# Attention in a hybrid layer: values ahead of q and k, and ScalarE's splits inside the heads

**Trace summary.** The page is one execution under the profiler, slowest core; times in us unless marked ns, Lnnn a source line. Parts: engine busy times, 40 slices in busy tenths (PEclk is TensorE's granted clock), DMA queues, the critical chain, the costliest instruction groups (busy, mean ns, idle before and its releaser), DMA issues. The chain is left out here.

```text
span 1707.5 us, 24285 instructions
## 1 busy us (share of the span) xinstructions
PE 1432.5 (84%) x7556; PEld 743.0 (44%) x7581; DVE 1075.8 (63%) x1818; ACT 733.5 (43%) x1170; POOL 683.1 (40%) x476
## 2 busy tenths in 40 slices
PE   5888988988866599959988887888888878998995
PEld 2333333433332266636653333333334335665664
DVE  6899999999988344315535557766656664432443
ACT  4556646655532144424532253343242344443442
POOL 4588778768745504561006000000000600151752
PEclk9899999999967699989997988987888889999998
DMA  6223222111810212231133021122020310122233
GB/s 178 99 75 124 75 75 75 53 71 75 143 50 15 90 32 72 58 101 50 54 69 89 15 58 29 31 56 57 2 56 25 77 61 27 43 82 40 69 82 97
DMA packets 109940, 112.19 MB, mean 66 GB/s; under 512 B 27810, under 2 KB 100644, under 8 KB 105236
## 3 DMA queue, kind: packets, MB, share of 16 engines
q1 hardware_dynamic: 101428, 93.58, 20.1%
q0 software_dynamic: 8416, 17.38, 3.4%
HBM read 77.94 MB, written 32.59 MB: 65 GB/s over the span
## 5 line engine op out<-in xcount | busy, mean ns | idle before, releaser
L704 POOL TENSOR_TENSOR dbu<-u,wd_sb 128x1024 f32<-128x1024 f32 x128 | 300.4, 2352 | 115.1 <-DVE h L1892 113.1
L2066 DVE TENSOR_TENSOR hid<-sg,score 128x512 f32<-128x512 f32 x156 | 107.2, 687 | 283.7 <-PE score L1390 274.6
L1332 PE MATMUL score<-hc,ident 128*128 128x512 f32 x512 | 259.1, 631 | 6.3 <-DVE gated L1869 6.3
L1892 DVE TENSOR_TENSOR_SCAN h<-bank,dbu 128x512 f32<-128x512 f32 x176 | 209.1, 1210 | 25.2 <-ACT bank L995 13.2
L995 ACT ACTIVATE bank<-dt,a_neg 128x512 f32<-128x512 f32 x176 | 120.3, 687 | 171.6 <-DVE h L1892 162.0
L807 POOL TENSOR_TENSOR qk_r<-qk_f,qk_p 128x1024 f32<-128x1024 f32 x8 | 17.0, 2122 | 412.7 <-ACT qk_p L1054 412.7
L1407 PEld LDWEIGHTS bank<-wd_sb,hidT 128*128 128x128 f32 x1248 | 153.9, 194 | 50.2 <-issue 49.9
L1407 PE MATMUL bank<-wd_sb,hidT 128*128 x1248 | 167.6, 278 | 3.9 <-ACT hidT L1026 3.3
L1026 ACT ACTIVATE hidT<-score 128x512 f32<-128x512 f32 x156 | 93.0, 596 | 177.9 <-PE score L1398 176.7
L1390 PE MATMUL bank<-wg_sb,xgT 128*128 x312 | 167.3, 619 | 2.0 <-ACT xgT L1012 2.0
L1390 PE MATMUL score<-wu_sb,xgT 128*128 x312 | 164.5, 610 | 0.0
(11 more groups left out here) (260 smaller groups left out, 2182.3 us busy)
## 6 DMA issues: line engine op xcount, KB each, us to landing
wd_sb<-b_rows SPq DMA_DIRECT2D x32, 1024.0 KB, 4.7
xg<-sorted_x SPq DMA_DIRECT2D x156, 64.0 KB
sorted_y<-y_sb SPq DMA_DIRECT2D x117, 64.0 KB
qk_parts<-qk_p SPq DMA_DIRECT2D x8, 768.0 KB, 3.7
qs<-qk_parts SPq DMA_DIRECT2D x96, 64.0 KB
ks<-qk_parts SPq DMA_DIRECT2D x96, 64.0 KB
wd_sb<-in_L_ffn_Wdown_dram SPq DMA_DIRECT2D x2, 2048.0 KB, 9.0
sorted_x<-zeros SPq DMA_DIRECT2D x1, 2574.0 KB, 27.6
```

Source lines behind the costliest of these rows:

```text
L704: nc.gpsimd.tensor_tensor(dbu[:, n % 2, :, :], u[:, p, :, :], b_sb[:, n % (2 * QUAD), None, :].to_broadcast([P, J, L]), ALU.mult).then_inc ...
L1332: mm = nc.tensor.matmul(bank_y[j][:, :], ident[:, :], hc[:, q, j, :], start=(n == 0), stop=(n == NS - 1))
L1892: vec.tensor_tensor_scan(h[:, n % 2, j, :], decay[(J * n + j) % DECAYS][:, :], dbu[:, n % 2, j, :], 0.0, ALU.mult, ALU.add).then_inc(s_h, 1)
L2066: vec.tensor_tensor(hid[:, p, :], sg[:, p, :], bank[2 + p][:, :], ALU.mult).then_inc(s_hd, 1)
```

**Old kernel.**

| what | value |
|---|---|
| median of 3 runs | 1700.32 us (1699.18 to 1700.92) |
| profiled execution: time, span | 1709.32 us, 1707.5 us |
| PE busy | 1432.5 us (84%) |
| DVE busy | 1075.8 us (63%) |
| ACT busy | 733.5 us (43%) |
| POOL busy | 683.1 us (40%) |
| `qk_r` and `qk_p` splits: ACT 1057 and 1056 ns, POOL 2122 and 2124 ns | 8 of each |

**Reference program.**

```python
def _L0_attn_b_ref(x, w_qkv, b_qkv, w_out, b_out):
    ...
    qkv = x @ w_qkv + b_qkv
    q, k, v = jnp.split(qkv, 3, axis=-1)
    ...
    scores = jnp.einsum('bhid,bhjd->bhij', q, k) * scale
    mask = _sparse_mask(n)          # j % 32 == 0, or |i - j| <= 64
    scores = jnp.where(mask, scores, -jnp.inf)
    attn = jax.nn.softmax(scores, axis=-1)
    out = jnp.einsum('bhij,bhjd->bhid', attn, v)
    ...
    return out @ w_out + b_out
```

**Modification.** TensorE projects v of batch b+2 ahead of q and k, and VectorE adds the bias to the values ahead of q's and k's. ScalarE's two splits of a batch leave the end of the step and stand ahead of head 1 and of head 5 of the following step. The sums that reuse the banks of q and k wait for `a_qf`, which says that q and k have been read. The first step (batch 0) is left without splits in its heads; those of batch 1 stay where they were.

```diff
 def att_step(b, p, i, more=True, at_head=None, turn=None):      # ScalarE
+    at_head = dict(at_head or {})
+    if not (isinstance(b, int) and b == 0):
+        at_head[1] = lambda: att_split(b + 1, 1 - p, (0,))
+        at_head[5] = lambda: att_split(b + 1, 1 - p, (1,))
     att_exps(b, p, at_head, more_heads=True)
     if turn:
         turn()
...
     att_split_max(b + 1, 1 - p, i)
-    if more:
-        att_split(b + 2, p)
...
# TensorE, att_project
-                for c in range(2):
-                    mm = nc.tensor.matmul(bank[6 + c][:, :], wqkv_sb[:, ts(c, D)], xt[:, p, :], start=True, stop=True)
-                mm.then_inc(a_qk, 1)
-
                 if not (isinstance(b, int) and b == 0):
                     pe.wait_ge(a_mx, NH * b)
...
                 mm.then_inc(a_v, 1)
+                for c in range(2):
+                    mm = nc.tensor.matmul(bank[6 + c][:, :], wqkv_sb[:, ts(c, D)], xt[:, p, :], start=True, stop=True)
+                mm.then_inc(a_qk, 1)
...
# TensorE, far_sums
                     pe.wait_ge(a_ef, G * b + g + 1)
 
+                    if g == 0:
+                        pe.wait_ge(a_qf, b + 1 if last else b + 2)
...
# VectorE
             def att_inputs(b, p):
 
+                dve.wait_ge(a_v, b + 1)
+
+                if not (isinstance(b, int) and b < 2):
+                    dve.wait_ge(a_pv, NH * (b - 1))
+                att_values(p, bank[2])
+                att_far_values(p, bank[4]).then_inc(a_va, 1)
                 dve.wait_ge(a_qk, b + 1)
 
                 if not (isinstance(b, int) and b == 0):
                     dve.wait_ge(a_sp, 2 * b)
                 vec.tensor_scalar(qk_f[:, 0, :], bank[6][:, :], bqk_sb[:, 0:1], DH ** -0.5, ALU.add, ALU.mult)
                 vec.tensor_scalar(qk_f[:, 1, :], bank[7][:, :], bqk_sb[:, 1:2], None, ALU.add).then_inc(a_qf, 1)
-                dve.wait_ge(a_v, b + 1)
-
-                if not (isinstance(b, int) and b < 2):
-                    dve.wait_ge(a_pv, NH * (b - 1))
-                att_values(p, bank[2])
-                att_far_values(p, bank[4]).then_inc(a_va, 1)
```

**Outcome.** Slower: a run takes 1.1% more time than it did.

The changed kernel takes 1720.60 us (median of 4 runs, 1711.43 to 1725.49) against 1700.62 us (4 runs, 1699.18 to 1703.40) before: slower by a factor of 1.0109, interval 1.006 to 1.0158. Its profiled execution took 1717.1 us. One execution, the profiled one of the changed kernel with halved loads (1720.6 us), counts as a slow run, over 1.5% above the fastest of its kernel, and is left out of that kernel's ratio.

A forecast was written before the change was run, and what follows sets the result against it. The turn between batches was taken as a chain: maxima's copy, three small DMAs, heads, with late loads giving gains back. 3 x -2.2 + 3 x 0.7 = -4.5 us, taken as -3.8: 1696.5 us, 1689 to 1704.

The forecast's parts named there:

- the strongest contrary way: Before the scores: loads bind in all six steps by about 1 us, their wait costs clock too; 1707 us; slower 0.18.
- the loads now land near 1084: Ahead of the next scores, begun at 1083.77: 5.2 us delay eats 5.0 slack; 2 us given back, 0.3 to 1 on top.
- The forecast delay of the split: ScalarE's second split moves from 1056.03 to about 1061.2, behind head 4's exponential: 5.2 us later, with store and loads behind it.
- the three steps that I took to be of this kind: Three of six attention steps where late loads give the 2 us back; entered in the sum as 3 x 0.7 us.
- the slack in the step I read: Between DMA engines busy until 1078.8 and TensorE's next scores at 1083.77: 5.0 us.
- The later steps: Three later steps, heads longer at a lower clock or with masks on TensorE: more slack, 2 to 2.5 us kept each.
- The 2 us gained per batch: At the turn between batches, two waits and 2.1 us of splits removed: heads finish about 2 us earlier, 12 us at most.
- the far scores: Values first frees the first far scores of their 2.42 us wait by up to 1.5 us, perhaps 0.7 left by three DMAs.
- a bonus if the clock did not drop: In the heads: more than the 12 us at most for six batches, if TensorE's granted clock does not drop; no size given.
- The splits inside the heads, forecast as mostly hidden: The 2.1 us of splits return inside the heads, where ScalarE mostly idles 0.57 to 1.9 us per head: mostly hidden.

**Why the prediction was wrong.**

Forecast was 1696.5 us, 1689 to 1704, with the strongest contrary way (loads that bind in all six steps) at 1707 us. Measured were 1720.60 us against 1700.62 us, ratio 1.0109 (1.006 to 1.0158). The sign and the size were both wrong.

**The main cause of the measured outcome** is that TensorE waits for the 24 loads of the next batch's q and k ahead of that batch's scores: 28.7 us in six steps, where the kernel before waited for no load. (Steps 1 to 6 are the batches whose heads carry the moved splits.) The second split, and so the store and the loads, comes 4.9 to 6.4 us later than before. When the loads were halved in the changed kernel and TensorE no longer waited for them, it took 1692.74 us against 1705.44 us for the kernel before with the same halved loads (one long execution of 1720.60 us is left out of the comparison). When the kernel before got nothing but a later store, it took 1743.72 us against 1701.47 us. With the splits alone in the heads, q and k still first, the ratio was 1.0092. In the two traces the wait is partly made up by heads that end sooner: the six steps are 9.15 us longer, and 7.2 us of what made up for it was luck in one step of the trace before. Without that luck an estimate from these numbers is some 16 us, beside 20.0 us between the medians.

**The step that failed: "the loads now land near 1084", 0.3 to 1 us beyond the old start of the scores, and in three steps not at all late.** The forecast delay of the split was right (5.2 us; 4.9 measured in that step), and so was the delay of the store (5.2 us). From the maxima's copy to the next scores, steps 1, 2 and 3 took 0.3, 6.2 and 6.0 us more than before, so only the first came out as forecast. Mis-sized was the way from the store to the scores. I took one step's 19.5 us, from the store until the DMA engines fell quiet, for the three steps that I took to be of this kind. Counted until TensorE starts, it was 22.9, 25.4, 27.2, 23.7, 24.8 and 26.3 us after the change. Three parts are in this:

- After the change the scores start 0.4 to 1.1 us after the DMA engines fall quiet (steps 1 to 5, in slices of 0.25 us), so the slack in the step I read was some 4 us and not 5.0. The Trainium skill has this in "DMA: Bandwidth & Descriptors", section "Anatomy of one DMA — SWDGE (gpsimd) path": most of a DMA's fixed cost of about 2 us is the receipt of its last write, and the semaphore moves only after it. That is stated for DMAs issued by GpSimd; our gap, for SyncE's, is shorter, and no run here shows what it is made of.
- The step read was one of the quick ones. From the first load to quiet it took 15.7 us; the next step of the same kernel took 19 us, the six together 14.3 to 19. After the change it was 18.5 to 22.8 us.
- In one step (step 2) the store itself took 5.4 us to land and not 3.7.

**The later steps do not keep 2 to 2.5 us each.** The forecast gave steps 4, 5 and 6 more slack, because their heads ran long in the one trace of before.

- Step 4 was luck of one execution: its heads ran at a granted clock of 0.59 (here and below, from 4 us after the maxima's copy to the heads' end) and took 45.1 us. At 0.70 after the change they ended after 38.0 us, and TensorE still waited 0.85 us.
- Step 5 ran at 0.85 in both traces and its heads ended 1.2 us sooner. But the store went 6.4 us later, and the loads took 20.5 us to quiet and not 14.3: the wait was 4.14 us.
- In step 6 the slack went away with the change itself. In all four traced kernels with the splits inside the heads its heads ran at 1.00 and ended 33.1 to 34.5 us after the copy; in the four with the splits at the end of the step they ran at 0.82 to 0.85 and took 38.2 to 41.9 us. The change gained 8.0 us here, and the longest wait of all, 9.05 us, took them.

**The 2 us gained per batch.** The exponentials did start earlier, by 2.96 us and not 2, and the far scores by 1.2 us and not 0.7. Little of it reached the end of the heads outside step 6: 1.9, 0.7, -0.4 and 1.2 us in steps 1, 2, 3 and 5, whose clocks were alike before and after but for step 3 (0.79 and 0.74). The forecast left open a bonus if the clock did not drop. In step 2 it stayed at 0.50 for some 8 us as before, where two idles of 1.0 and 1.2 us had replaced one of 2.6; in step 6 the bonus came.

**The splits inside the heads, forecast as mostly hidden, are hidden in part.** The second one is: in step 2 TensorE waits for no exponential behind it. The first stands between the exponentials of heads 0 and 1, and in step 2 TensorE idles 1.20 us until the exponential behind it is done. With halved loads the heads of step 2 took 33.5 us up to the next scores against 34.35 us before the change, both at 0.83: of the 2.96 us gained at their start 0.8 us were left.

**Not forecast: the order matters by itself.** Values first with the splits left at the end gave a ratio of 1.0069 (1.0003 to 1.0136), since ScalarE then waits 4.05 us and not 2.73 us for q and k and starts the exponentials 1.32 us later. The first step of attention, where the change keeps this arrangement, was 1.0 us longer with the change and 0.6 us longer with values first alone.

**The clock behind the wait.** The strongest contrary way held that the wait for the loads would cost clock too, and that was so. In step 2, after 6.86 us of waiting, the scores ran 7.5 us at a granted clock of 0.51 and the time from the scores to the next copy was 24.00 us against 22.46 us: 1.5 us on top, while in a step with 0.85 us of wait nothing was added. The Trainium skill says it in "TensorE: Matmul & The Clock Gate", section "Loop structure matters more than you think": a long wait for a DMA ahead of the matmuls leaves them on the low clock. The trace agrees.

Left open: why the same 24 loads take 14.3 to 19 us in the kernel before and 18.5 to 22.8 us in the changed one. From the first load to quiet the DMA engines moved 101 GB/s before and 84 GB/s after in step 2, but step 3 of the kernel before also ran at 84 GB/s.

**What to carry to other kernels.**

Before work is moved later to clear an engine's path, follow everything that hangs on it to its next reader, and count the slack until that reader can start, not until the DMA engines fall quiet. Read slack and transfer time in every repetition and set the longest transfer against the shortest stretch that hides it; a repetition that ran at a low clock shows slack that may not be there, and the change itself can take it away, as in step 6. A gain in front of a wait is worth nothing beyond that wait's slack, and here it was worth less, as the wait also cost clock.

**What the runs showed of the hardware.**

- The kernel before, unchanged, took 1691.29 to 1715.98 us in 12 executions on one chip; the mean granted clock of its TensorE was 0.921 in the shortest and 0.905 in the longest. The same heads took 34.4 us at a granted clock of 0.83 or 45.1 us at 0.59 in one execution of the kernel before. Differences under half a per cent need many runs in such a kernel.
- Whether the clock drops in step 6 went with the place of the splits, in eight traces of eight: 1.00 with them inside the heads, 0.82 to 0.85 with them at the end of the step. There TensorE idled 1.18 us for an exponential before the change and 0.66 us after it. In the other steps the clock dropped with either arrangement.
- GpSimd's part of the second split took 2.43 us inside the heads in three steps, where VectorE's masks run beside it, and 2.12 us before. The Trainium skill has this in the "GPSIMD Engine Reference", section "8. Key points": GpSimd shares its SBUF interfaces with VectorE, and VectorE's instructions with two SBUF inputs contend with it. The masks are such instructions. 0.3 us is no part of the explanation above.
